# Adapted layers on eight cores: the first layer's adapter adds behind row 3, its rows 4 to 7 in other PSUM banks, the weight splits one row ahead, 62 warming matmuls

### What is the reference?

```python
# per batch entry b: its own adapter, rank 16
A, Bm = lora_As[adapter_mapping], lora_Bs[adapter_mapping]
x = x + (x @ W.T + b + (x @ A) @ Bm * 2.0)          # L0: W is 1024 x 1024
gate = x @ W_gate.T + adapter(x)                    # L1: 1024 -> 2752
up   = x @ W_up.T + adapter(x)
x = x + (silu(gate) * up) @ W_down.T + adapter      # 2752 -> 1024
x = x + adapter2(x)                                 # L2, rank 16
x = x + adapter3(x)                                 # L3, rank 16
```

### What does the change do?

Four things are changed together. The adapter's adds of rows 0 to 3 are issued behind row 3 instead of rows 0 to 2 behind row 2. L0's rows 4 to 7 are accumulated in `proj[1]`, `proj[2]`, `proj[3]` and `acc[2]`; of them only row 7 waits for an eviction, that of row 2, and L1's first adapter projection, which writes `proj[1]`, waits for that of row 4. Unit 4 is split ahead of the first eviction, unit `m + 5` in the turn of row `m`. The warming matmuls are 62 instead of 18.

```diff
-FIRST_ADD = 2
-WARM_UP = 18
+FIRST_ADD = 3
+WARM_UP = 62
...
+        l0_bank = acc + [proj[1], proj[2], proj[3], acc[2]]
...
             round_rows(t0, T_0)
+            unit_hi(RING)
             for m in range(KH):
-                if m < KH - 1:
-                    unit_hi(m + RING)
+                if m < KH - 2:
+                    unit_hi(m + RING + 1)
...
-                nc.vector.scalar_tensor_tensor(res[:, m, :], acc[m % 4][:, 0:TB], bias_sb[:, m:m + 1], res[:, m, :],
+                nc.vector.scalar_tensor_tensor(res[:, m, :], l0_bank[m][:, 0:TB], bias_sb[:, m:m + 1], res[:, m, :],
                                                ALU.add, ALU.add).then_inc(done, 1)
...
-                    nc.vector.tensor_tensor(res[:, m, :], acc[m % 4][:, TB:2 * TB], res[:, m, :], ALU.add
+                    nc.vector.tensor_tensor(res[:, m, :], l0_bank[m][:, TB:2 * TB], res[:, m, :], ALU.add
...
             rows_of(r0, rows_sum).then_inc(rows_ready, 1)
+            unit_lo(RING)
             for m in range(KH):
                 x1(m)
-                if m < KH - 1:
-                    unit_lo(m + RING)
+                if m < KH - 2:
+                    unit_lo(m + RING + 1)
...
             def add_b0(m):
-                mm(bank(m), b_first[:, tile(m)], r0[:], stop=True).then_inc(group_done, 1)
+                mm(l0_bank[m][:, 0:TB], b_first[:, tile(m)], r0[:], stop=True).then_inc(group_done, 1)
...
             for m in range(KH):
-                if m >= 4:
-                    pe.wait_ge(x1_done, m - 3)
+                if m == KH - 1:
+                    pe.wait_ge(x1_done, 3)
...
                     if m in WIDE:
-                        wide(acc[m % 4][:], m, k, x_both[:, k], k == 0)
+                        wide(l0_bank[m][:], m, k, x_both[:, k], k == 0)
                     else:
-                        thrice(bank(m), m, k, xhi[:, k, :], xlo[:, k, :], k == 0)
+                        thrice(l0_bank[m][:, 0:TB], m, k, xhi[:, k, :], xlo[:, k, :], k == 0)
...
             pe.wait_ge(factor_done, F_AGU)
+            pe.wait_ge(x1_done, 5)
             for k in range(KH):
```

### Where does the old version spend its time?

The page is one execution under the profiler, slowest core; times in us unless marked ns, Lnnn a source line. Parts: engine busy times, 40 slices in busy tenths (PEclk is TensorE's granted clock), DMA queues, the critical chain, the costliest instruction groups (busy, mean ns, idle before and its releaser), DMA issues.

```text
span 243.9 us, 3492 instructions; the slowest of 8 cores (240.0 to 243.9 us)
## 1 busy us (share of the span) xinstructions
PE 230.9 (95%) x1356; PEld 203.5 (83%) x1356; DVE 160.1 (66%) x250; ACT 129.9 (53%) x215; POOL 19.4 (8%) x35
## 2 busy tenths in 40 slices
PE   7388899999999999999999999999999999999991
PEld 7276789888888888888888888888988888888981
DVE  1555899589866687657888666866946565566222
ACT  3453664468755567545777546755744443333011
POOL 8500110004410100000200000000000000000000
PEclk9769999999999999999999999999999999999997
DMA  6898665536995565454497543445475554610004
GB/s 137 189 293 298 211 235 198 199 133 195 315 302 207 203 222 191 163 180 134 154 288 249 191 167 107 191 169 192 175 271 172 175 172 172 197 64 0 0 3 172
DMA packets 8624, 44.43 MB, mean 182 GB/s; under 512 B 1088, under 2 KB 1744, under 8 KB 4384
## 3 DMA queue, kind: packets, MB, share of 16 engines
q1 hardware_dynamic: 7344, 40.11, 49.2%
q0 software_dynamic: 1120, 3.84, 5.5%
q10 hardware_dynamic: 144, 0.26, 0.3%
HBM read 43.16 MB, written 1.05 MB: 181 GB/s over the span
## 4 chain that ended last, share of the span: by engine, by line
PE 87%; DMA 5%; SPq 3%; DVE 1%; ACT 1%; issue 0%
PE acc L797 83%; DMA raw<-in_weights 5%; PE proj L797 4%; SPq L270 2%; SPq L266 1%; DVE b_first L569 1%; ACT res L550 0%; ACT whi L356 0%; DVE wlo L560 0%; ACT rows_hi L356 0%; DVE r L652 0%; DVE r_uv L652 0%; DVE rows_sum L648 0%
## 5 line engine op out<-in xcount | busy, mean ns | idle before, releaser
L797 PE MATMUL acc<-x_both,whi 128*128 128x512 f32 (+1 forms) x424 | 147.0, 389 | 4.5 <-DVE x_both L560 4.5
L797 PE MATMUL acc<-x_both,wlo 128*128 128x256 f32 x408 | 115.0, 282 | 0.0
L560 DVE TENSOR_TENSOR wlo<-raw,whi 128x1024 fp32r<-128x1024 f32 (+2 forms) x76 | 88.6, 1167 | 31.6 <-ACT whi L356 31.6
L797 PEld LDWEIGHTS acc<-x_both,whi 128*128 128x128 f32 x424 | 79.2, 189 | 20.4 <-issue 5.7
L356 ACT ACTIVATE whi<-raw 128x1024 fp32r<-128x1024 f32 (+2 forms) x76 | 76.5, 1007 | 20.1 <-PE acc L797 13.4
L797 PEld LDWEIGHTS acc<-x_both,wlo 128*128 128x128 f32 x408 | 78.0, 191 | 1.3
L797 PE MATMUL acc<-act_both,whi 128*128 128x512 f32 (+1 forms) x189 | 59.6, 370 | 0.0
L797 PE MATMUL acc<-act_both,wlo 128*128 128x256 f32 x168 | 47.0, 280 | 0.0
L797 PEld LDWEIGHTS acc<-act_both,whi 128*128 128x128 f32 x189 | 34.1, 188 | 5.8
L797 PEld LDWEIGHTS acc<-act_both,wlo 128*128 128x128 f32 x168 | 31.7, 189 | 0.1
L356 ACT ACTIVATE x_both<-res 128x256 fp32r<-128x256 f32 (+2 forms) x20 | 9.2, 461 | 36.3 <-DVE res L675 16.7
(11 more groups left out here) (116 smaller groups left out, 140.0 us busy)
## 6 DMA issues: line engine op xcount, KB each, us to landing
raw<-in_weights SPq DMA_DIRECT2D x33, 1024.0 KB, 6.1
raw<-in_weights SPq DMA_DIRECT2D x4, 512.0 KB, 10.7
out_y<-res SPq DMA_DIRECT2D x3, 256.0 KB, 3.1
raw<-in_weights SPq DMA_DIRECT2D x4, 128.0 KB, 4.7
res<-in_x SPq DMA_DIRECT2D x2, 256.0 KB, 4.6
raw<-in_weights SPq DMA_DIRECT2D x2, 256.0 KB, 8.8
raw<-in_last_weights SPq DMA_DIRECT2D x1, 512.0 KB, 3.8
res<-in_x SPq DMA_DIRECT2D x1, 384.0 KB, 7.3
```

Of the source, the lines that this page charges most:

```text
L560: return nc.vector.tensor_tensor(dst, src, hi.bitcast(F32), ALU.subtract)
L797: return pe.matmul(dst, stationary, moving, start=start, stop=stop)
```

### How fast was the old version?

| | before |
|---|---|
| median of 3 runs | 247.16 us (246.81 to 247.79) |
| the profiled execution | 245.73 us |
| its span on the slowest core, 6 | 243.9 us |
| spans of the other cores | 240.0 (core 5) to 243.5 us (core 2) |
| TensorE busy | 230.9 us, 95% of the span |
| VectorE busy | 160.1 us, 66% |
| ScalarE busy | 129.9 us, 53% |
| mean granted TensorE clock, cores 6 and 5 | 0.981 and 0.999 |
| wait of TensorE's first adapter add (L829) for `r0` | 1.65 us on core 6, 1.07 on core 2, 0.55 on core 0, none on cores 4 and 5 |

### What did the forecast say?

TensorE was taken to bound the kernel. 1.7 us gained at the hole less a 0.4 us wait leaves 1.3, plus 0.2 for warming: 247.16 - 1.3 - 0.2 = 245.7 us, range 244.4 to 246.9.

### Faster or slower?

The kernel needs nearly the same time, 0.4% less.

The changed kernel takes 246.22 us in the median of 20 runs (245.4 to 248.03), where the kernel before takes 247.24 us in 20 runs of the same series. The ratio is 0.996 with a 95% interval of 0.994 to 0.9979: 1.0 us faster, 0.5 to 1.5 us by the interval.

A forecast was written before the change was run, and what follows sets the result against it.

The forecast's parts named there:

- The hole's worth: TensorE before the first adapter add: row 3 fills the slowest core's 1.65 us wait for r0, gaining 1.7 us.
- That weights still arrive in time for row 4: TensorE at row 4, started at about 27.0 instead of 28.76 us: weights still arrive in time, no wait expected.
- That VectorE gives part back: VectorE's evictions start 1.2 us later; r_gate and r_up end at 49.3 to 49.8, a new wait of about 0.4 us.
- The warming matmuls: Kernel start: 44 more end near 10.5 us, before the last x at 12.7, and the clock should stay high.
- the predicted 0.2 us of the kernel's time: Added warming matmuls: little on the slowest core, 0.2 us added as other runs may have a helped core last.
- The sum: Whole kernel: 247.16 - 1.3 - 0.2 = 245.7 us.
- The other side: Added warming matmuls stay at 0.22 us, end at 15.2, push rows 0, 1 and projection back 2 us: 247.9 us.

### Why was the prediction right in its direction, and what it mis-sized?

**What made the kernel faster.** The main cause is the wait for `r0` ahead of the first adapter add, now filled with row 3's matmuls. Before, it was 0 to 1.65 us by core, 0.72 on average; after, none. The stretch from the adapter's projection to the start of the second layer shrank by 0.62 us on average, from 20.57 to 19.95. With the adds, banks and splits changed but 18 warming matmuls kept, the kernel was still 0.7 us faster than before (ratio 0.9974, 0.9953 to 0.9995). With 62 warming matmuls alone it was not faster (1.0004, 0.9981 to 1.0027).

**The hole's worth.** The prediction took the wait of the slowest core, 1.65 us, and put 1.7 us into the sum for filling it. For one core that was about right. Core 6 went from 21.58 to 19.75 us between projection and L1, partly by luck: in the execution after, weight unit 3's rounding started 2.48 us behind unit 2's on it, in the one before 4.18. Cores 5 and 2, where it was 4.06 and 4.25 us after, took 19.86 and 20.05 us, so 1.5 to 1.7 us less than core 6 before. As a term of the kernel's time the 1.7 us were mis-sized, and that is the step that missed. The hole is longer the later unit 3 lands behind unit 2, and shorter the later the projection starts. Core 4, with 1.84 us between the two roundings, had none and went from 19.72 to 20.12 us; core 2, with 4.28 us between them but a projection that started 3.36 us behind unit 2's rounding (core 6: 2.58), waited 1.07 us. Filling the holes gains nothing on a core that has none, and such a core can then be the last one. An estimate from the spans before: each core's wait taken off its own span leaves core 4 last, at 243.2 us, only 0.7 us under core 6's 243.9. In place of 1.7 us the average core gained 0.62. The prediction had one profile, but with eight cores in it, and took the slowest.

**That weights still arrive in time for row 4** missed on a few cores. With unit 3 landing late, `r0` and behind it unit 4's split end late. Row 4 waited 0.53 us on core 0, whose unit 3 started 4.70 us behind unit 2, and about 0.2 us on cores 2 and 4.

**That VectorE gives part back** held. Evictions start with the adds, so the chain behind them that makes `r_gate` and `r_up` for L1's first tiles ended late. The new wait was put at 0.4 us and measured 0.25 on core 6; the stretch that holds it grew by 0.27 us on average. It came from the place of one semaphore: when it was raised behind `r_up` instead of `r_gu`, the stretch from L1 to the last output matmuls fell from 198.19 to 197.92 us. The chain had to pass a weight split and `bgu_f` on VectorE first (46.33 to 48.32 us on core 6), though ScalarE's copy was there at 47.56. The Trainium skill's page "TensorE: Matmul & The Clock Gate", section "Architectural detail: the array is 16× 32×32, not 1× 128×128", says that ScalarE's and VectorE's queues are strictly first in, first out; the trace agrees, as the add that reads this copy started only at 48.32 us, behind `bgu_f`.

**The warming matmuls** ended at 10.83 us on core 6, against 10.5 predicted, ahead of the matmul on the last `x` at 13.31, and the clock stayed full there, as said. On core 1 it did not: TensorE waited 1.93 us for `x` up to 14.25 us, and from 15 to 18 us the granted clock was 0.51. The Trainium skill's page "TensorE: Matmul & The Clock Gate", section "Part 1: The HAM clock gate (the "warmup" mystery)", says that half rate is the default and activity releases it; on core 6 the trace agrees, with 0.22 us for each of the 18 warming matmuls of before and 0.14 over the last 52 of the 62. This is read from the matmuls' length, as the profile's granted clock is 1.00 already from 1.40 to 5.60 us. But the projection waits for `a_first`, which follows unit 2's split: it now starts 2.57 us behind unit 2's landing on every core, 0.32 us better than before on average, with TensorE idle up to 2.03 us ahead of it. With 18 warming matmuls it started 2.82 us behind, so the added ones bring 0.25 us at this point. That they bring the predicted 0.2 us of the kernel's time can't be confirmed: with and without the added ones the intervals overlap (0.994 to 0.9979 against 0.9953 to 0.9995, from two series). The mean spans of all cores, with a standard error of about 0.1 us each, don't show it either: the changed kernel lies 0.59 us under before with 18 warming matmuls, and 0.87 us with 62 and the wait for `r_gate` taken away, which alone is worth 0.27.

**The sum.** A gain of 1.3 us (1.7 less 0.4) and 0.2 for the warming was predicted, so 245.7 us; 246.22 was measured, 1.0 us under before and inside the range. The parts read from the traces add up to 0.32 + 0.62 - 0.27 = 0.67 us on the average core. Where the rest of the 1.0 us comes from isn't shown, and there may be none, as the interval reaches from 0.5 to 1.5 us. **The other side**, warming matmuls at 0.22 us to the end, did not happen.

**What the hole needed.** Issuing the adds later is not enough. With 62 warming matmuls and the adds behind row 3 but the old banks and split order, TensorE waited 1.91 us for unit 4's split instead, the clock fell on three cores, and the kernel took 248.88 us, 0.8% more than before by the ratio (1.0054 to 1.0108). The early split of unit 4, in VectorE's idle time ahead of the adds, and a bank that needs no eviction for row 4 are what turn the reordering into a gain. The two weren't tried apart.

### What carries over to other kernels?

Read a wait on every core before you price it: here it was 1.65 us on one core and nothing on two, the mean was 0.72, and the kernel gained 1.0 us (0.5 to 1.5). When work is moved into a hole, look at what the work behind it needs next, and give that its resources (a bank, a split) in the same change, or the hole only moves. Before adding warming matmuls, look at what ends last behind them: here it was the landing and split of a weight unit, and 62 warming matmuls alone brought nothing that could be measured.

### What did the runs show of the hardware?

In the kernel with only the adds and the warming changed, a wait of 1.90 or 1.91 us in full work was followed, on three of eight cores, by a granted clock that fell to half: stretches of 3 us at 0.58 to 0.85, where the other cores read 1.00 after the same wait. In the changed kernel a wait of 1.93 us on core 1 was followed by such a fall (0.51 from 15 to 18 us), and one of 2.03 us on core 6, ahead of the projection, was not (1.00 up to 25 us). So such a hole has a price that differs by core: in the first kernel the stretch from projection to L1 took 1.4 us more where the clock fell. The landing of the same weight unit differed between cores of one execution by 3.5 us (14.14 to 17.68) before and by 3.4 us (14.51 to 17.95) after, more than all that the change moved.
